# Routing each token once: 43, 51 and 25 expert blocks in place of 45, 53 and 26

### Which function is being tuned?

```python
# L1 (gelu): 8 experts, the best 2 of each token, gates = softmax of their logits
h = gelu(einsum('td,edh->teh', xn, w1) + b1);  y = einsum('teh,ehd->ted', h, w2) + b2
# L2 (swiglu): 16 experts, the best 2, and two shared experts for all tokens
ye = einsum('eni,eih->enh', silu(ge) * ue, wd)
# L3 (relu): 8 experts, the best 1, times its probability
h = relu(x @ Wi_e) @ Wo_e
```

### What was edited?

The constants and the block counts go by 2304 tokens in place of 2376. The last tile now holds image 63 first and then images 61 and 62, so that the doubled tokens stand in the same rows, 36 to 107, of tiles 20 and 21. In tile 21 only rows 0 to 35 are chosen for and sent (`own`, `choose`, `send_rows`); the rest of its `chose` is set to zero once. The doubled tokens of tile 21 take their result rows from tile 20: `find_slots` adds, to column 21, column 20 times a column `twice` that is one from row 36 on. Both copies of a token are still gathered, added and normed.

```diff
-MAXB = 53
-DEPTH = (NT * T + BLOCK - 1) // BLOCK
+MAXB = 51
+TOK = 64 * IMG
+DEPTH = (TOK + BLOCK - 1) // BLOCK
...
-    return (NT * T * top + (BLOCK - 1) * E) // BLOCK
+    return (TOK * top + (BLOCK - 1) * E) // BLOCK
...
+def own(t):
+    return IMG if t == NT - 1 else T
...
+def choose(dve, chose, iota, picks, a, b, TOP, E):
+    for x, y in ((a, min(b, NT - 1)), (NT - 1, b)):
+        if x < y:
+            rows = own(x)
+            ins = dve.tensor_tensor(chose[0:rows, x:y], iota[0:rows, 0:E].unsqueeze(1).unsqueeze(1).broadcast_to([rows, y - x, TOP, E]),
+                                    picks[0:rows, x:y, :].unsqueeze(3).broadcast_to([rows, y - x, TOP, E]), ALU.is_equal)
+    return ins
...
+def find_slots(then, dve, cst, sl, found, TOP):
+    then(dve.tensor_tensor(found[:, :, 0:TOP], sl[:], found[:, :, 0:TOP], ALU.add))
+    then(dve.scalar_tensor_tensor(found[:, NT - 1, 0:TOP], found[:, NT - 2, 0:TOP], cst["twice"][:, 0:1], found[:, NT - 1, 0:TOP],
+                                  ALU.mult, ALU.add))
+    then(dve.tensor_copy(cst["slots"][:, 0:TOP].rearrange("p c t -> p t c"), found[:, :, 0:TOP]))
...
 def send_rows(pool, cst, rows, TOP, tiles):
     for t in tiles:
+        n = own(t)
         for c in range(TOP):
-            at = bass.IndirectOffsetOnAxis(ap=cst["spots"][:, t, c:c + 1], axis=0)
-            pool.indirect_dma_start(out=cst["xs"], out_offset=at, in_=rows[:, t, :], in_offset=None).then_inc(cst["sent"], 16)
+            at = bass.IndirectOffsetOnAxis(ap=cst["spots"][0:n, t, c:c + 1], axis=0)
+            pool.indirect_dma_start(out=cst["xs"], out_offset=at, in_=rows[0:n, t, :], in_offset=None).then_inc(cst["sent"], 16)
...
+                    dve.memset(chose[:, NT - 1], 0.0)
                     K.then(dve.tensor_copy(base[:, 0], cst["seed"][:, 0:E]))
...
-                    K.then(dve.tensor_tensor(slots[:, 0:TOP].rearrange("p c t -> p t c"), sl[:], gates[:, :, 0:TOP], ALU.add))
+                    find_slots(K.then, dve, cst, sl, gates, TOP)
...
-                        o = p * C
-                        if p + 1 < NP:
-                            ins = dve.bn_stats(bst[:, m, p, :], yf[:, m, o:o + C])
-                        else:
-                            dve.bn_stats(bst[:, m, p, :], yf[:, m, o:o + T])
-                            ins = dve.bn_stats(bst[:, m, p + 1, :], yf[:, m, o + T + 2 * IMG:o + C])
+                        ins = dve.bn_stats(bst[:, m, p, :], yf[:, m, p * C:min(p * C + C, TOK)])
...
-    return np.concatenate([t[:21 * T].reshape(21, T, -1), t[None, 61 * IMG:64 * IMG]])
+    return np.concatenate([t, t[61 * IMG:63 * IMG]]).reshape(NT, T, -1)
...
+    A["twice"] = n[:, None] >= IMG
```

More of the change, by code:

```diff
@@ L2109, in routing_constants @@
            "seed": ([T, 16], A["seed"]), "count": ([1, MAXB], A["blocks"]), "upto": ([16, 3, 16], A["upto"]),
-           "steps": ([16, 1], A["steps"]), "gb": ([128, 4], A["gelu_gb"])}
+           "steps": ([16, 1], A["steps"]), "gb": ([128, 4], A["gelu_gb"]), "twice": ([T, 1], A["twice"])}
     cst["laid"], cst["lay"] = S.sem("laid"), []
@@ L2285, in pick @@
                         K.then(dve.tensor_copy(picks[:, a:b, :], idx[:, a:b, 0:TOP]))
-                        K.then(dve.tensor_tensor(chose[:, a:b], iota[:, 0:E].unsqueeze(1).unsqueeze(1).broadcast_to([T, n, TOP, E]),
-                                                 picks[:, a:b, :].unsqueeze(3).broadcast_to([T, n, TOP, E]), ALU.is_equal))
+                        K.then(choose(dve, chose, iota, picks, a, b, TOP, E))
                         if TOP == 2:
@@ L2984, in pick @@
                     K.then(dve.tensor_copy(picks[:, a:b, :], idx[:, a:b, 0:TOP]))
-                    K.then(dve.tensor_tensor(chose[:, a:b], iota[:, 0:E].unsqueeze(1).unsqueeze(1).broadcast_to([T, 2, TOP, E]),
-                                             picks[:, a:b, :].unsqueeze(3).broadcast_to([T, 2, TOP, E]), ALU.is_equal))
+                    K.then(choose(dve, chose, iota, picks, a, b, TOP, E))
                     K.then(dve.tensor_tensor(both[:, a:b], chose[:, a:b, 0], chose[:, a:b, 1], ALU.add))
@@ L3680, in stage_quantised @@
         tm = S.sb("tm", [128, 8, NP])
-        bst = S.sb("bst", [CH, 2, NP + 1, 6])
+        bst = S.sb("bst", [CH, 2, NP, 6])
         bmv = S.sb("bmv", [CH, 2, 2])
@@ L4574 @@
     o = np.asarray(r.results[0]["out"])
-    return np.concatenate([o[:21].reshape(63 * IMG, D), o[21, 2 * IMG:]]).reshape(64, IMG, D)
+    return o.reshape(NT * T, D)[0:TOK].reshape(64, IMG, D)
```

### What does the profiler show before the change?

How to read it: one execution, slowest core, us unless ns; L and a number is a source line. 1 busy time by engine, 2 the same in 40 slices (tenths; PEclk the granted TensorE clock), 3 DMA queues, 4 the chain that set the end, 5 groups by cost and what they waited for, 6 DMA issues and landing times. The chain is left out here.

```text
span 2663.7 us, 47821 instructions
## 1 busy us (share of the span) xinstructions
PE 2220.1 (83%) x18071; PEld 1965.6 (74%) x18071; DVE 1463.9 (55%) x3517; ACT 888.3 (33%) x1921; POOL 907.3 (34%) x817
## 2 busy tenths in 40 slices
PE   8999995699699749987999889998999967564792
PEld 8888883477588639985766679998999966443692
DVE  2677767566577746227999733332432236866213
ACT  0333336522254313334555411111111114764111
POOL 0323235600100253338776502301111136554325
PEclk9999986699899759998999989999999989555796
DMA  9500000160000336540000050104666631002452
GB/s 271 184 1 1 1 1 19 37 192 2 1 2 2 140 94 184 176 131 21 16 11 6 1 205 26 31 1 160 210 209 211 213 117 39 1 1 79 133 178 74
DMA packets 125725, 225.21 MB, mean 85 GB/s; under 512 B 15862, under 2 KB 96306, under 8 KB 118458
## 3 DMA queue, kind: packets, MB, share of 16 engines
q1 hardware_dynamic: 114938, 203.87, 23.3%
q0 software_dynamic: 10560, 18.29, 2.4%
HBM read 169.06 MB, written 53.02 MB: 83 GB/s over the span
## 5 line engine op out<-in xcount | busy, mean ns | idle before, releaser
L2596 POOL COPY bl_swiglu_w<-ahead_w2swiglu_w 128x1152 f32 x53 | 60.7, 1147 | 370.6 <-PE psum L2648 275.9
L2690 ACT ACTIVATE bl_swiglu_sg<-psum 128x384 f32<-128x384 f32 x106 | 52.0, 490 | 311.9 <-PE psum L2637 311.9
L2626 PE MATMUL psum<-bl_swiglu_xt,bl_swiglu_w 128*128 128x128 f32 x1272 | 152.9, 278 | 1.7 <-DVE bl_swiglu_hid L2727 1.1
L2626 PEld LDWEIGHTS psum<-bl_swiglu_xt,bl_swiglu_w 128*128 128x128 f32 x1272 | 151.0, 194 | 2.3 <-issue 2.3
L2717 DVE COPY bl_swiglu_xt<-psum 128x256 f32<-128x256 f32 x53 | 22.5, 425 | 207.1 <-PE psum L2607 207.1
L2099 POOL DMA_INDIRECT rows_in<-tower_h,tower_spots x66 | 65.3, 990 | 157.2 <-DVE tower_spots L2997 124.3
L2702 ACT ACTIVATE bl_gelu_hid<-psum,bl_gelu_w 128x128 f32<-128x128 f32 x270 | 74.2, 377 | 115.9 <-POOL bl_gelu_w L2596 112.9
L2648 PE MATMUL psum<-bl_swiglu_w,bl_swiglu_hid 128*128 128x192 f32 x636 | 112.1, 327 | 0.0
L2596 POOL COPY bl_gelu_w<-ahead_w2gelu_w 128x1350 f32 x45 | 60.3, 1362 | 149.9 <-DVE bl_gelu_y L2737 136.9
L2929 ACT ACTIVATE shared_sg<-psum 128x432 f32<-128x432 f32 x66 | 35.0, 530 | 206.5 <-PE psum L2866 206.5
L2648 PEld LDWEIGHTS psum<-bl_swiglu_w,bl_swiglu_hid 128*128 128x128 f32 x636 | 102.1, 190 | 0.1
(11 more groups left out here) (683 smaller groups left out, 6062.8 us busy)
## 6 DMA issues: line engine op xcount, KB each, us to landing
bl_swiglu_w<-in_swiglu_w SPq DMA_DIRECT2D x53, 1152.0 KB, 5.2
rows_in<-tower_zeros SPq DMA_DIRECT2D x2, 14592.0 KB, 47.8
bl_gelu_w<-in_gelu_w SPq DMA_DIRECT2D x45, 576.0 KB, 4.0
bl_relu_w<-in_relu_w SPq DMA_DIRECT2D x26, 576.0 KB, 4.1
ahead_w2swiglu_w<-in_swiglu_w SPq DMA_DIRECT2D x1, 9216.0 KB
tok_x<-in_x SPq DMA_DIRECT2D x11, 648.0 KB, 12.5
ahead_w2gelu_w<-in_gelu_w SPq DMA_DIRECT2D x1, 5400.0 KB
bl_swiglu_xr<-rows_in SPq DMA_DIRECT2D x53, 96.0 KB, 2.0
```

Of the source, the lines that this page charges most:

```text
L2596: pool.tensor_copy(w2[:, n % DEEP], w2all[:, e, :].rearrange("p e n -> p (e n)")).then_inc(s_w2, 1)
L2626: pe.matmul(up_tile(n, j, i, side), w[:, o:o + 128], xt[:, n % 2, side, :], start=(i == 0), stop=False, skip_group_check=True)
L2690: act.activation(sg[:, j], bank_pair(n, j)[:, 0, 0:3 * BLOCK].rearrange("p (i n) -> p i n", i=3), ACT.Silu).then_inc(s_silu, 1)
```

### How fast was the old version?

| | us |
|---|---|
| runs, median of 3 (lowest to highest) | 2679.78 (2667.89 to 2680.46) |
| profiled execution: span from first to last instruction | 2663.7 |
| busy in it: PE | 2220.1 (83%) |
| busy in it: PE weight loads, DVE, POOL, ACT | 1965.6, 1463.9, 907.3, 888.3 |

### What was expected?

PE was taken to bound the block stages, each removed block giving back its time. -8.70 - 13.07 - 4.73 - 0.20 = -26.7 us from the median 2679.78 gave 2653.1 us, own range 2638 to 2659, 8 in 10: 2637 to 2662.

### Did it help?

Run time went down by 1.0%.

| | before | after |
|---|---|---|
| median of 4 runs, us | 2676.70 (2667.89 to 2680.46) | 2647.55 (2644.98 to 2649.45) |
| profiled execution, us | 2665.5 | 2647.63 |
| its span, us | 2663.7 | 2645.8 |
| blocks: gelu, swiglu, relu | 45, 53, 26 | 43, 51, 25 |

The ratio is 0.9896, with a 95% interval of 0.9877 to 0.9916: 29 us less. The median lies 5.6 us under the forecast of 2653.1 and inside its own range of 2638 to 2659. (In after the profiled execution's own time is its span and 1.83 us; before's 2665.5 is an estimate worked out with that.) The two spans, however, are only 17.9 us apart. That gap of 11 us is the thing to explain, besides the terms.

The account below looks back on a forecast made before the run.

Parts of the forecast that it names:

- gelu, 2 blocks: gelu blocks, 45 to 43: one full pair goes and the odd last block stays, -8.70 us.
- swiglu, 2 blocks: swiglu blocks, 53 to 51: two periods of 6.537 us each go, -13.07 us.
- relu, 1 block: relu blocks, 26 to 25: tail -4.21, second block's turn -0.20, one store fewer before the gather -0.32; together -4.73 us.
- statistics: Last pair's statistics on DVE: two calls and a smaller joining in place of four calls, on the path, -0.2 us.
- short sends: Routing, tile 21: sends of 36 rows in place of 108; taken as 0, bounds nothing to 2.0 us saved.
- DVE in the relu routing: Relu routing: three or four added DVE operations, taken as 0 behind POOL's work, +0.6 us if DVE is last.
- sends beside DVE: Routing: POOL sends running beside the two added DVE slot operations may lengthen, 0 to +0.7 us, taken as 0.
- the tail is that of gelu: End of relu blocks: a single last block takes gelu's 9.87 us where relu's pair took 14.08, -4.21 us.
- sends cost in proportion to rows: Routing rival, more than the sum: short sends cost by rows and POOL's later work shrinks, up to 4 us; chance 0.07.
- slower period: Block stages rival: other addresses lengthen periods, 0.11 us on each of 119 blocks eating 13 us, 2666 us; chance 0.07.
- lower price of a block: Swiglu blocks: by a skill's 81 ns per matmul, two blocks would give about 1.8 us less; no chance given.
- The forecast is wrong if a stage outside moves by over 2 us: Stages the change leaves alone: a move of over 2 us in one would show the forecast wrong.

Follow-up runs that it names:

- before again: The kernel before, with no edit, profiled once more: median 2673.95 us of 10 runs, ratio 1.0003 to before.
- second dose: The kernel after with two more blocks taken from each of gelu, swiglu and relu (41, 49, 23): median 2615.94 us, ratio 0.9763 to before.
- five copies: The kernel after with the last added DVE copy of the slots made five times in every routing: 2642.91 us, single run.
- experiment 4: The kernel before with 24 relu blocks in place of 26, nothing else changed: 2670.06 us, single run.
- The two edits: The kernel after, once with the last slots copy made five times (2642.91 us), once without the sends of tile 21 (2635.63 us).

### Why was the prediction right?

The forecast case held: PE bounds the block stages and each block gives back its period. By its terms, with the means over the profiled executions of each kind (3 with the old counts, before, before again and the new routing alone; 5 with the new ones, all but the second dose and relu with 24):

| term | predicted | measured |
|---|---|---|
| gelu, 2 blocks | -8.70 | 213.8 to 205.0: -8.8 |
| swiglu, 2 blocks | -13.07 | 360.1 to 347.5: -12.6 |
| relu, 1 block | -4.73 | 130.2 to 125.4: -4.8 |
| statistics | -0.20 | the operations 1.48 to 1.31: -0.17; in the whole stage, 278.2 to 278.5, not to be seen |
| short sends (bounds 0 to -2.0) | 0 | gelu routing 63.6 to 64.3 with the old, 63.2 in after: -0.4 to -1.1; relu's 33.8 to 33.4: -0.4 |
| DVE in the relu routing (bounds 0 to +0.6) | 0 | 0, all in the slack |
| sends beside DVE (bounds 0 to +0.7) | 0 | 0: no longer sends than before, with five copies neither |
| stages outside | 0 | shared experts -0.5 |

The measured terms add up to 26.3 us in the blocks, 0.8 to 1.5 in the two routings, 0.2 in the statistics and 0.5 in the shared experts: 27.8 to 28.5, where the forecast had 26.7. The interval of the ratio is 22.5 to 32.9 us and holds both. Of the 5.6 us by which the median lies under the forecast, 3.1 are the median of before, 2679.78 by its first three runs and 2676.70 by four: that part is chance and no merit or fault of the terms.

*gelu.* One pair, 8.70 us between the starts of two full pairs. In the pair of profiles it was only 7.9, since the first result came 18.3 in place of 17.4 us behind the first matmul; that beginning varies by itself, from 17.4 to 18.2 us in the four executions with 45 blocks. From the first result to the end of the last copy it went from 184.0 to 184.4 us to 175.4 to 175.8.

*swiglu.* The step was "two periods", and both went: from the first result to the end of the last copy it is 335.5 us in each execution with 53 blocks and 322.4 in each with 51, 13.07 less. What was missed is at the two edges. Between the first and the last block's start it is 12.9 us less (341.6 to 328.7), as the first two blocks took 14.90 in place of 14.71. And from the last copy's end to the first gather it is 3.22 us after, 2.92 before (2176.47 - 2173.55). By start times that is 3.6 against 3.3 in four of the five executions with 51 blocks, that with only the counts changed among them; without the short sends it is 3.3, and with 49 blocks too. Why, no run shows. The term was mis-sized by 0.4 us: it let nothing at the stage's edges move.

*relu.* The step "the tail is that of gelu" was right to a hundredth: 9.86 us against 14.08, where the forecast had 9.87. The two smaller ones came too. The turn: the last period is 8.48 in place of 8.70, as in gelu. The stores: copy to gather is 3.13 to 3.14 us in all four executions that end on a pair, relu's with 24 blocks among them, and 2.82 to 2.84 in five of six that end on a single block, 3.04 in the profile of after. Without the stage's beginning the block gave 5.0 us (experiment 4); the beginning was 0.2 longer in the mean and hid that.

*The short sends.* The bound "two thirds" was far off. A send of 36 rows takes 0.89 to 0.90 us where one of 108 takes 0.99: a third of the rows saves a tenth of the time. The estimate from the two is 1.3 ns a row, and some 0.85 us that do not depend on rows. The rival by which the sends cost in proportion to rows falls with it. Its other half, that what goes on behind POOL's record shrinks, holds in the relu routing only: 3.95 us in place of 4.26 once the last send is a short one, which with the 0.1 of the send is that routing's 0.4. In the gelu routing it stays at 6.05. There all that was gained lies in the sends' own time, 44.5 to 45.2 us in sum with the old routing and 43.8 to 44.1 with the new: the two short ones save 0.2, and only three sends take over 1.05 us where it was four to six. The last long one, beside DVE's work on the slots, takes 1.20 to 1.25 us in place of the 1.31 to 1.36 with the old routing. Why fewer sends are long, no run shows. The term was taken as nothing and 0.8 to 1.5 us came. That lies inside its bounds, but most of it not for their reason, the smaller size of a send.

*DVE in the relu routing.* This was the close call: DVE's end lay after POOL's record by 0.42 us. The argument from gelu, that something of POOL's goes on behind its record, carried it. The test that the prediction named came out as it should: DVE's end is now 1.26 us after POOL's, and SP issues 2.69 us after it, not 3.84. The two edits then showed the floor of 2.10. In the second dose DVE ended another 0.2 us later and SP still came 3.95 us behind POOL. So "+0.6 if DVE is last" didn't come, but 1.15 us of slack are spent.

*The two rivals against the gain.* A slower period would show at once: 6.537 and 8.70 us in both. The lower price of a block, by which the two swiglu blocks would give 1.8 us less, falls with the 13.07 us that went between first and last result. The clock stays at 0.98 to 0.99 through the block stages, that is at the 2.4 GHz level but for their first matmuls (swiglu's first 24 records take 5.31 us, later ones 2.84), and no wait broke the stream.

*The statistics.* From the start of the last pair's statistics to the end of the joining it was 1.48 us (2405.50 to 2406.97) and is 1.31 (2393.46 to 2394.77):

```profile
2393.46 0.52 DVE L4179 BATCH_NORM_STATS2 qa_bst<-qa_E 96x6 f32<-96x144 f32 x2 [0.32 <-POOL qa_E L3797]
2394.01 0.76 DVE L4303 BATCH_NORM_AGGREGATE qa_bmv<-qa_bst 96x2 f32<-96x66 f32 x2
```

*The clearing.* Predicted 45.3 us each, measured 45.8, hidden all the same:

```profile
rows_in<-tower_zeros SPq DMA_DIRECT2D x2, 13824.0 KB, 45.8
```

**What the prediction had wrong** is a test, not a term: "The forecast is wrong if a stage outside moves by over 2 us." The first attention stage moved by 9.4 us in the first pair of profiles with nothing to do with the change. Taken at its word the test would have thrown out a right forecast. Its threshold came from nowhere: one profile of before can't say how far a stage moves by itself. The prediction did have this spread in its range, through the 12.6 us between the runs of before, but gave it no place. The runs put most of it in this stage: 11.7 us between the shortest and longest of ten, while the swiglu blocks stay within 0.7 us at equal counts.

The shared experts' 0.5 us lies at the very end of their stage. From DVE's last operation there to SP's first fetch for swiglu it is 2.6 us in the four executions with the old count of swiglu (1816.36 - 1813.73 in before) and 2.1 in the six with fewer blocks, also where only the counts were changed. With 49 blocks it is the same as with 51, so it doesn't go by the number of blocks alone; the constant `MAXB` is 51 in both. The slots of that routing are found some 45 us earlier, so a shorter routing isn't the cause either. What is, wasn't tried. Nor was the cause of the varying clock in the first attention stage.

### What carries over to other kernels?

Where PE is busy for 99% of a stage at a steady clock, a unit of work taken from it gives back its period, to the hundredth in the swiglu blocks here, read from the starts of the same matmul some dozens of units apart; the last unit is priced by its own tail, from another stage that already ends the way this one will. Before a difference between two profiles is put down to a change, look at the same stage in a second profile of the unchanged kernel: here a stage that the change doesn't touch hid a third of the gain. And an added operation is free only as far as the slack goes: measure that slack by making the operation longer until the next stage starts later.

### What did the runs show that was not expected?

- An indirect send of 36 rows costs 0.89 to 0.90 us of POOL, one of 108 rows 0.99, each with a pause of 0.30 behind it. Fewer rows in a send save next to nothing; fewer sends save 1.20 to 1.29 us each, where POOL is last.
- From POOL's last send record to SP's next fetch it is 6.01 to 6.05 us in the gelu routing (5.59 without the short sends) and 3.95 to 4.26 in the relu routing, and with DVE last 2.10 us behind DVE. POOL's record of an indirect DMA ends well before others can go on.
- The first attention stage takes from 357.7 to 369.4 us with unchanged code, at granted clocks of 0.91 down to 0.89 over the first 355 us of SP's wait. Quantised attention doesn't do this: it stays between 278.2 and 278.5 us in ten executions.
